# Attention groups without a loop, reciprocals of the softmax sums through small DMAs, a new TensorE order

### What does this kernel compute?

```python
xn = layernorm(x)                                   # x: 2 x 2048 x 1024, f32
q, k, v = heads(xn @ Wq.T), heads(xn @ Wk.T), heads(xn @ Wv.T)   # 32 query heads, 8 key heads, width 32
q, k = rope(q), rope(k)
scores = einsum('bhgtd,bhkd->bhgtk', q, k) / sqrt(32)
scores = where(causal, scores, finfo(f32).min)
ctx = einsum('bhgtk,bhkd->bhgtd', softmax(scores), v)
s = merge(ctx) @ Wo.T
g = silu(xn @ (qw * sw).T + bias)
return x + s * g
```

### What was edited?

The groups are written out one after another, with constants in all waits in place of counts from a loop register. The reciprocals no longer go through VectorE's transposes: four DMAs gather one row of sums for each head into a tile of 128 x 16, VectorE inverts that tile, one DMA stores it to DRAM, and one DMA reads it back, broadcast to the 32 partitions of each head. The steps follow the end of a query block by a fixed number of score steps. The load for the next group but one is issued when the group's last evacuation has been scheduled. The letters are in a new order, and the maxima run 116 ahead.

```diff
-NORM_STAGES = 4
 SHIFT_STAGES = 4
-SPLIT_STEPS = 2
+AFTER = {1: ("gather",), 2: ("invert",), 3: ("scatter", 0), 4: ("scatter", 1), 6: ("split",)}
 STEPS = [(qb, kt) for qb in range(NQB) for kt in range(TT * (qb + 1))]
 MAXIMA = [(qb, h, t, c) for qb in range(NQB) for c in range(qb + 1) for h in range(G) for t in range(TT)]
...
-MAX_AHEAD = 130
+MAX_AHEAD = 116
+VALUES_BEHIND, SUMS_BEHIND = 0, 0
 TENSOR_ORDER = """
-SMSMMSSMSMSMSSSVSSMSUSSMSMSMSSMSVMSSMSMMVSSMVMSMSMUSMSMUMUMMSSSMMVSMMSUMSSMSVMSSVSMSSMUSMSSVSSMS
-VSMSSMMSVSMSMMSMSMUMSSMSMVSMSUSVMSUUMSMSSMMVSVMSMSSVSMMSSVSMSMSMUSMMSMVSMSMSMMUSMMSSMMUMMSSSMVMM
-SMVMSMSSMVSUSMSMSVSMUMSSSMSMMVSSMMMUSSMSMMSVSMSMVUUMMSSMSMVVSMSMSMSVSMMSSUSSMMSMVMSSMSMMVSMSMSMM
-SMVMSSMMSUMSMSMMSVMMSSMMVMMSUMSMSVMSSSMVSMMSMVSMMSMSSMVMSSMSMMUMSSMMSVMSMMUSMMUMSMSUMSMSSMVMUMMV
-UVUM
+SMMSSSMMMSMSSMSVSMMSSMSVSSMMSUSMSSMMSVMSSMMSUSMSSMMUSMVUMSMMSSMVSMMSMSVMMSSMVSSMMSUMSMSMSVMMSSMS
+VSMSMSVSSMMSSMSUSSMMMSUMSVMSSMVMMSSMUMSMMSUUMSMSSMMMVVSMSSMMSVSMSSMMSVSMSMMSSUMMMSSVSMSSMUMMSSSM
+MUSMSVMSMMSUSMSMMVMSMSSMVSMMMSVSSVSSMMMSSUMSVMSVMSSMUMMSUUMSSSMMMVSUMSMVMSMMSSMSVSSMMSMSVMSSMSMM
+SUSMMSSMVSMMMSSVSMMSSMMUMSSMSVMMVMSSMSMUSVSMSMMVSMMSSVMSMSSUMSSMSVSMMMSUMMSSVMSSVSSMMSMUSMMUVMVM
+UUMM
...
-    norms, shifts, splits = [], [], []
-    for period in range(3):
-        at = {"S": 0, "M": MAX_AHEAD, "V": 0, "U": 0}
-        keep = period == 2
+    shifts, norms = [], []
+    ended = collections.Counter()
+    for period in range(4):
+        at = {"S": 0, "M": MAX_AHEAD, "V": -VALUES_BEHIND, "U": -SUMS_BEHIND}
+        keep = period == 3
 
         def put(group, *item):
             if keep:
                 out.append((group - period, *item))
+
+        def end(group, qb):
+
+            ended[group, qb] += 1
+            if ended[group, qb] == 2:
+                put(group, "evac", qb)
+                norms.append([0, group, qb])
 
         for x in letters:
             k = at[x]
@@ -684,12 +693,14 @@
             if x == "S":
                 put(period, "score", k // G, k % G)
                 if k % G == G - 1:
-                    for s in splits:
-                        s[0] -= 1
-                    if splits and splits[0][0] == 0:
-                        _, group, qb = splits.pop(0)
-                        put(group, "split", qb)
                     put(period, "tile", k // G)
+                    for s in norms:
+                        s[0] += 1
+                        if s[0] in AFTER:
+                            put(s[1], AFTER[s[0]][0], s[2], *AFTER[s[0]][1:])
+                        if s[0] == 1 and s[2] == NQB - 1:
+                            put(s[1], "reload")
+                    norms = [s for s in norms if s[0] < max(AFTER)]
             if x == "M":
                 group, j = period + k // n_m, k % n_m
                 put(group, "max", j)
@@ -700,21 +711,18 @@
                 if j == n_m - 1 or MAXIMA[j + 1][0] != MAXIMA[j][0]:
                     put(group, "shift", MAXIMA[j][0], 0)
                     shifts.append([1, group, MAXIMA[j][0]])
-                if norms:
-                    s = norms[0]
-                    put(s[1], "norm", s[2], s[0])
-                    s[0] += 1
-                    if s[0] == NORM_STAGES:
-                        norms.pop(0)
-                        splits.append([SPLIT_STEPS, s[1], s[2]])
             if x == "V":
-                put(period, "values", k)
+                group, step = period + k // n_v, k % n_v
+                put(group, "values", step)
+                qb, kt = STEPS[step]
+                if kt == TT * (qb + 1) - 1:
+                    end(group, qb)
             if x == "U":
-                put(period, "sum", k)
-                qb = UNITS[k][0]
-                if k == n_u - 1 or UNITS[k + 1][0] != qb:
-                    put(period, "evac", qb)
-                    norms.append([0, period, qb])
+                group, n = period + k // n_u, k % n_u
+                put(group, "sum", n)
+                qb = UNITS[n][0]
+                if n == n_u - 1 or UNITS[n + 1][0] != qb:
+                    end(group, qb)
...
+    rsum_dram = nc.dram_tensor("sum_inverses", [2, P, G * TB // P], F32, kind="Internal").ap()
+    rsum_rows = [rsum_dram[s].rearrange("(h j) i -> h (j i)", h=G).unsqueeze(1).broadcast_to([G, DH, TB]) for s in range(2)]
...
-        sums_t = sb("sums_t", [P, TB // DH, DH], F32)
-        rsum = sb("rsum", [P, TB // DH], F32)
+        sums_in = sb("sums_in", [P, G * TB // P], F32)
+        rsum = sb("rsum", [P, G * TB // P], F32)
...
-        class At:
-
-
-            def __init__(self, eng, i, k):
-                self.eng, self.i, self.k = eng, i, k
...
-        def over_groups(eng, body):
-
-            body(At(eng, None, -1), [s for s in sched if s[0] == 1])
-            body(At(eng, None, 0), [s for s in sched if s[0] >= 0])
-            with eng.Fori(0, NGROUP // B - 1) as i:
-                for k in range(1, B + 1):
-                    body(At(eng, i, k), sched)
-            body(At(eng, None, NGROUP - 1), [s for s in sched if s[0] <= 0])
-            body(At(eng, None, NGROUP), [s for s in sched if s[0] == -1])
-
-        def ring_at(at, off, n, j):
-
-            return (n if at.parity(off) == 0 else 0) + j
+        def over_groups(body):
+
+            for g in range(-1, NGROUP + 1):
+                body([(g + off, *item) for off, *item in sched if 0 <= g + off < NGROUP])
 
...
+                    if kind == "reload" and g + B < NGROUP:
+
+                        wait(sp, raw_done, (g + 1) * 2 * NQB)
+                        load(g + B)
+                    if kind == "gather":
+
+                        qb = s[0]
+                        wait(sp, raw_done, g * 2 * NQB + 2 * (qb + 1))
+                        wait(sp, inverted, g * NQB + qb)
+                        for h in range(G):
+                            sp.dma_start(sums_in[h * DH:(h + 1) * DH, :], sraw[h * DH:h * DH + 1, qb % 2, :]
+                                         ).then_inc(gathered, 16)
+                    if kind == "scatter" and s[1] == 0:
+                        qb = s[0]
+                        wait(sp, inverted, g * NQB + qb + 1)
+                        sp.dma_start(rsum_dram[qb % 2, :, :], rsum[:, :]).then_inc(rsum_out, 16)
+                    if kind == "scatter" and s[1] == 1:
+
+                        qb = s[0]
+                        wait(sp, rsum_out, 16 * (g * NQB + qb + 1))
+                        wait(sp, ctx_ready, 3 * (g * NQB + qb - 2) + 1)
+                        sp.dma_start(rden[:, qb % 2, :], rsum_rows[qb % 2]).then_inc(spread[qb % 2], 16)
                     if kind == "split":
                         qb = s[0]
-                        wait(sp, ctx_ready, at.count(3 * NQB, off, 3 * (qb + 1)))
-                        sp.sem_inc(passed, 1)
-                        sp.dma_start(ctx_dram[at.head(off), :, :, u * T + qb * TB:u * T + (qb + 1) * TB],
-                                     cpair[:, qb % 2, :, :]).then_inc(ctx_stored[qb % 2], 16)
-                        if qb == NQB - 1 and at.i is not None:
-
-                            assert off == -1
-                            load(at.head(1), at.parity(1))
-
-            over_groups(sp, body)
+                        wait(sp, ctx_ready, 3 * (g * NQB + qb + 1))
+                        col = slice(g % B * T + qb * TB, g % B * T + (qb + 1) * TB)
+                        sp.dma_start(ctx_dram[g // B, :, :, col], cpair[:, qb % 2, :, :]).then_inc(ctx_stored[qb % 2], 16)
+
+            over_groups(body)
...
                     if kind == "split":
                         qb = s[0]
+                        n = g * NQB + qb
                         raw = craw[:, qb % 2, :]
-                        wait(pool, norm_done, at.count(N_NORM, off, (qb + 1) * NORM_STAGES))
-                        wait(pool, raw_done, at.count(2 * NQB, off, 2 * (qb + 1)))
+                        wait(pool, spread[qb % 2], 16 * (n // 2 + 1))
+                        wait(pool, raw_done, 2 * (n + 1))
                         nc.gpsimd.tensor_tensor(raw, raw, rden[:, qb % 2, :], ALU.mult).then_inc(ctx_ready, 1)
-                        wait(pool, ctx_ready, at.count(3 * NQB, off, 3 * qb + 1))
-
-                        wait(pool, ctx_stored[qb % 2], at.count(16 * NQB // 2, off, 16 * (qb // 2)))
-                        pool.sem_inc(passed, 1)
+                        wait(pool, ctx_ready, 3 * n + 1)
+
+                        wait(pool, ctx_stored[qb % 2], 16 * (n // 2))
                         nc.gpsimd.tensor_copy(cpair[:, qb % 2, 0, :], raw).then_inc(ctx_ready, 1)
-                        wait(pool, ctx_ready, at.count(3 * NQB, off, 3 * qb + 2))
+                        wait(pool, ctx_ready, 3 * n + 2)
                         nc.gpsimd.tensor_tensor(cpair[:, qb % 2, 1, :], raw, cpair[:, qb % 2, 0, :],
                                                 ALU.subtract).then_inc(ctx_ready, 1)
 
...
                     if kind == "evac":
                         qb = s[0]
```

(131 more changed lines are left out.)

44 lines of the change are left out of this document (21 added, 23 removed).

### What did one profiled run look like?

The page is one execution under the profiler, slowest core; times in us unless marked ns, Lnnn a source line. Parts: engine busy times, 40 slices in busy tenths (PEclk is TensorE's granted clock), DMA queues, the critical chain, the costliest instruction groups (busy, mean ns, idle before and its releaser), DMA issues. The chain is left out here.

```text
span 3292.4 us, 100163 instructions
## 1 busy us (share of the span) xinstructions
PE 3009.7 (91%) x35168; PEld 1387.5 (42%) x35168; DVE 2364.4 (72%) x5513; ACT 1714.5 (52%) x3028; POOL 1411.8 (43%) x1307
## 2 busy tenths in 40 slices
PE   4499999999979999999999999999999999969999
PEld 4254544445432344444344444444444434324444
DVE  8657655676539989988888888888898898602222
ACT  3221222212212787787687787777778778750000
POOL 1010011100111767676676686676676667650000
PEclk6699999999986999999999999999999999989999
DMA  5212222122150011011011011101101101025553
GB/s 230 80 60 67 88 83 84 52 81 87 58 146 4 12 40 40 10 40 40 10 43 40 23 27 40 37 13 40 40 10 40 40 9 43 12 85 201 201 201 135
DMA packets 171641, 213.30 MB, mean 65 GB/s; under 512 B 60160, under 2 KB 137984, under 8 KB 170880
## 3 DMA queue, kind: packets, MB, share of 16 engines
q1 hardware_dynamic: 166528, 189.87, 19.0%
q10 hardware_dynamic: 4608, 16.78, 1.4%
HBM read 126.35 MB, written 79.69 MB: 63 GB/s over the span
## 5 line engine op out<-in xcount | busy, mean ns | idle before, releaser
L954 ACT ACTIVATE prob<-p_sc,exp_scale 128x512 f32<-128x512 f32 (+3 forms) x2560 | 1421.8, 631 | 456.3 <-PE p_sc L1073 435.3
L910 POOL TENSOR_TENSOR psum<-prob 128x512 f32<-128x512 f32 x768 | 964.7, 1290 | 201.0 <-ACT prob L954 200.9
L985 DVE TENSOR_REDUCE mpart<-p_max 128x1 f32<-128x512 f32 x1536 | 965.3, 678 | 108.4 <-PE p_max L1057 104.2
L1057 PE MATMUL p_max<-ks,qs 96*32 96x512 f16 (+3 forms) x10240 | 876.1, 365 | 85.7 <-DVE mpart L985 51.0
L1073 PE MATMUL p_sc<-qs,ks 98*32 98x512 f16 (+3 forms) x10240 | 820.8, 354 | 23.8 <-issue 18.6
L1087 PE MATMUL p_val<-prob,vs 128*32 128x512 f32 (+3 forms) x5120 | 592.5, 537 | 5.7 <-POOL prob L890 3.8
L989 DVE CUSTOM_DVE_ANT_0 p_max<-p_max,future 128x128 f32<-128x128 f32 (+3 forms) x1024 | 486.3, 509 | 89.1 <-PE p_max L1057 61.4
L1057 PEld LDWEIGHTS p_max<-ks,qs 96*32 96x32 f16 x10240 | 281.9, 96 | 587.4 <-DVE mpart L985 258.5
L1073 PEld LDWEIGHTS p_sc<-qs,ks 98*32 98x32 f16 x10240 | 283.9, 96 | 432.3 <-ACT prob L954 249.3
L402 POOL TENSOR_TENSOR z<-z,bias 128x512 f32<-128x512 f32 x64 | 83.5, 1305 | 795.0 <-ACT z L553 795.0
L583 PE MATMUL acc<-xt,w_qkv 128*128 128x512 f16 x1920 | 420.5, 381 | 1.9 <-ACT xt L513 1.2
(11 more groups left out here) (88 smaller groups left out, 1998.7 us busy)
## 6 DMA issues: line engine op xcount, KB each, us to landing
qs<-q_pairs SPq DMA_DIRECT2D x192, 128.0 KB, 3.6
xin<-in_x SPq DMA_DIRECT2D x32, 512.0 KB, 4.8
q_pairs<-pair SPq DMA_DIRECT2D x64, 256.0 KB, 2.6
gate<-gout SPq DMA_DIRECT2D x64, 256.0 KB, 2.0
context_pairs<-cpair SPq DMA_DIRECT2D x64, 256.0 KB, 2.7
cx<-context_pairs SPq DMA_DIRECT2D x16, 1024.0 KB, 9.2
x_again<-in_x SPq DMA_DIRECT2D x32, 512.0 KB, 4.7
gin<-gate SPq DMA_DIRECT2D x32, 512.0 KB, 5.5
```

The lines of the kernel that those rows point to most:

```text
L910: nc.gpsimd.tensor_tensor(total, prob[:, (step - 1) % P_GEN, h, :] if begins else total, prob[:, slot, h, :], ALU.add).then_inc(tile_added, 1)
L954: nc.scalar.activation(prob[:, step % P_GEN, h, o:TB], bank[:, o:TB], ACT.Exp, scale=c["exp_scale"][:, 0:1]).then_inc(exp_done, 1)
L985: nc.vector.reduce_max(into, bank[:, 0:TB], AX.X).then_inc(max_taken, 1)
L1057: ins = nc.tensor.matmul(out[w:w + DH, 0:width], qs[u][0:KD, qb, h, t * P + w:t * P + w + DH], ks[u][0:KD, cb * TB:cb * TB + width], start ...
```

### How fast was the old version?

| what | value |
|---|---|
| median of three runs | 3291.87 us (3288.87 to 3301.41) |
| the profiled execution, its own time | 3294.13 us |
| its span | 3292.4 us |
| granted TensorE clock, mean | 0.95 |
| TensorE busy | 3009.7 us (91%) |
| VectorE busy | 2364.4 us (72%) |
| ScalarE busy | 1714.5 us (52%) |
| GpSimd busy | 1411.8 us (43%) |
| attention, about | 940 to 3010 us of the span |

### What was predicted before the run?

The prediction took TensorE as the limit in attention, busy 229 of 240 us. Savings of 19 us (loop), 31 us (waits for maxima) and 9 us (start) sum to 59 us, from 3292 to about 3233 us, range 3175 to 3282.

### Faster or slower?

The kernel now needs 1.5% more time.

The changed kernel takes 3338.3 us (3334.4 to 3354.2) against 3290.4 us beside it: a ratio of 1.0148, 95% interval 1.0107 to 1.0188. It is slower by 48 us, where 59 us less were forecast. The profiled execution took 3334.4 us, its span is 3332.6 us.

The account below looks back on a forecast made before the run.

Parts of the forecast that it names:

- the small DMAs of the softmax sums: In attention's normalizations: they lie off the path, since two buffers each leave about one query block of time; no cost counted.
- The loop: In attention, TensorE's seven waits for the issue of a score, one per loop turn, should go: 18.6 us.
- The lighter VectorE: In attention, without the copy and transposes, half of TensorE's 62 us of waits for VectorE's maxima goes: 31 us.
- The start: Before attention's first score, 14 fewer maxima run alone, at 0.68 us each: about 9 us saved.
- The strongest way to the other side: TensorE's new order is worse for the banks: 6 us more waiting in each of 16 groups, 96 us, giving 3329 us.

### Why was the prediction wrong?

**The main cause.** The prediction let the small DMAs of the softmax sums lie off the critical path, because two buffers leave each normalization about a query block of time. The data had that time; the engines' queues had not. VectorE, GpSimd and SyncE each work through one queue in order, and each came to a wait for a small DMA with other work behind it on which TensorE's work hung: VectorE the maxima, SyncE the next gather, and GpSimd the multiplication whose result SyncE's store waited for. At each change of groups but the last SyncE held the gather of the new block behind that store; at the change shown VectorE stood 9.6 us at a reciprocal of 0.24 us, and TensorE stood 8.1 us. With the same DMAs, the same loads and the same order of TensorE's work, and only the steps behind the gather put two score steps later in their queues and the store four, the kernel took 3164.3 us in place of 3338.3. These 174 us are the price of the waits. In the two profiled executions TensorE waits 155 us less for VectorE's maxima (8.6 us in place of 163.5) and 20 us more for GpSimd's masks (20.5 in place of 0.2), and its busy time is 37.6 us less for the same matmuls (2926.5 and 2964.1), at a mean granted clock from 1100 to 2780 us of 1.00 in place of 0.96. Together that is 172 us, and the spans differ by 170 (3332.6 and 3162.2). Most of the waiting lay in fourteen stalls of 8.1 to 8.9 us. So the change itself was worth more than was forecast: with its waits placed late it takes 127 us less than the kernel before (3164.3 and 3291.3), not 59. The Trainium skill's page "PSUM — Partial Sum Buffer" (section "Engine vs sequencer instructions") calls the queues of ScalarE, VectorE and GpSimd strict FIFO. The trace agrees: maxima whose scores were ready stood up to 9.59 us behind one reciprocal.

**The chain, link by link.** With the store of the finished context alone moved two score steps back in SyncE's queue the time was 3273.2 us; with the 16 loads alone moved behind the spread it was 3295.9 us, and GpSimd's wait for the spread fell from 68.5 to 3.8 us. Each takes a part; neither takes all, since VectorE still reaches its wait too early, by up to 4.0 us with the store moved and 7.1 us with the loads moved. With the store moved TensorE also stood 32.3 us for GpSimd's masks, which then came behind the wait for the spread.

**The loop: right in kind, mis-sized.** The prediction counted 18.6 us, seven waits in which the profile names no releaser, as one for each turn of the loop. Six of them are the jumps back, 2.7 to 4.15 us each; the seventh is 0.3 us. The loop alone written out in the old kernel brought 54 us (3291.3 to 3237.6). The term left out TensorE's busy time, which also fell, by 38.2 us (3009.7 to 2971.5); with the 18.6 us of standing that is the difference of the two spans, 56.9 us. A part of the 38.2 is the clock: in the five microseconds behind each of the six waits the mean granted clock was 0.50 four times and 0.66 twice, which gives away 4 x 2.5 + 2 x 1.7 = 13.4 us. What makes the rest stays open: the whole program also has 14,035 instructions fewer (100,163 and 86,128), and the PSUM banks no longer restart their rotation every two groups. The Trainium skill's page "Runtime: NRT & Kernel Launch" (section "Instruction fetch mechanics") says that a taken branch to code that is not held breaks the sequential prefetch and stalls the engine until its code is fetched. The trace agrees in that TensorE stood 4.15 us at one turn for nothing that the profile shows, while VectorE (3.55 us) and ScalarE (4.18 us) waited for it; it does not show the fetch itself.

**The lighter VectorE: right in kind, too small.** The prediction took half of TensorE's 62 us of waits for maxima as gone. In the changed kernel they rose to 163.5 us, because of the main cause. With that removed they are 8.6 us: nearly all of it goes, not half. The new order has no such effect without the lighter VectorE: with the order, the lead and the loads of the changed kernel, but the reciprocals back on VectorE, these waits were 105.7 us and the time 3287.0 us, 123 us more than with the small DMAs and late steps.

**The start: right.** Fourteen maxima fewer before the first score were to give 9 us; from the first maximum to the first score it is 64.0 us, 10.1 less. What the prediction left out is the end: after the last block nothing hides gather, store and spread, and from the last score to the first output product it is 28.6 us in place of 21.7.

**The strongest way to the other side named the wrong suspect.** The prediction gave 3329 us to a worse order of TensorE's work, near the measured 3338, but by another mechanism, so that the nearness is chance. With the old order and the old lead put back beside the small DMAs the kernel took 3395.7 us, 57 more. Beside the old normalization it is the other way round: with the reciprocals back on VectorE the kernel took 3287.0 us, 49 us more than the old kernel with the loop written out (3237.6), which differs from it in the order, the lead and the time of the loads; which of the three costs the 49 us was not separated. How the 73 us between the kernel with only its loop written out and the best one (3164.3) divide between the order, the lead, the loads and the lighter VectorE stays open too.

### What carries over to other kernels?

Work that is moved from an engine to a DMA leaves a wait in that engine's queue, and its price is not the DMA's time but all that stands behind the wait. So put the consumer as many steps behind the issue as the slowest landing needs, the one under a burst of loads, and look in the issuing queue for what can hold the issue itself: a store that waits for a third engine belongs behind a gather that waits for nothing. For a stall of TensorE count the slow clock that follows it too.

### What was not expected of the hardware?

Behind each of the fourteen stalls of TensorE of 8.1 to 8.9 us the mean granted clock of the next 10 us was 0.68 to 0.77; at the stall of 8.1 us that is shown it was 0.71, which gives away 2.9 us, so that its price is nearly 1.4 times its length. Behind a stall of 4.15 us at a turn of the loop 5 us ran at 0.50. In the fastest kernel, without long stalls, the granted clock is 1.00 in a window of 240 us (0.96 in the changed one). And loads that keep the DMA engines 0.99 busy at 211 GB/s for 10 us cost TensorE nothing there: it was busy 10.00 of 10 us. The same burst made a store of 8 KB land late: 4.46 us lay between its issue and that of the DMA that waits for it, where 1.42 us lay between the two in the changed kernel away from a burst.
